# Splitting a tile's local-attention score matmuls around the first projection

**Profiler page.** The page is one execution under the profiler, slowest core; times in us unless marked ns, Lnnn a source line. Parts: engine busy times, 40 slices in busy tenths (PEclk is TensorE's granted clock), DMA queues, the critical chain, the costliest instruction groups (busy, mean ns, idle before and its releaser), DMA issues. The chain is left out here.

```text
span 2006.2 us, 60826 instructions
## 1 busy us (share of the span) xinstructions
PE 1859.7 (93%) x23634; PEld 1262.8 (63%) x23634; DVE 1591.3 (79%) x3047; ACT 1590.0 (79%) x4069; POOL 1371.3 (68%) x2364
## 2 busy tenths in 40 slices
PE   5899999768999999999999999999999999999984
PEld 4556556536667666666666676666666666666662
DVE  5566777668888888888888888888888888888862
ACT  3676666447888888988898888988889888988874
POOL 0465555368777777877778777777777777787750
PEclk9999999979999999999999999999999999999998
DMA  4200000010000100001000010000100000000000
GB/s 126 84 1 1 1 1 1 1 44 2 8 18 5 48 8 8 18 2 51 7 8 7 13 50 7 8 5 15 51 7 8 2 18 8 8 7 2 8 7 26
DMA packets 53046, 35.15 MB, mean 18 GB/s; under 512 B 35716, under 2 KB 48392, under 8 KB 51992
## 3 DMA queue, kind: packets, MB, share of 16 engines
q1 hardware_dynamic: 50152, 29.00, 5.1%
q10 hardware_dynamic: 2608, 2.26, 0.4%
HBM read 23.88 MB, written 1.09 MB: 12 GB/s over the span
## 5 line engine op out<-in xcount | busy, mean ns | idle before, releaser
L1408 DVE TENSOR_TENSOR b_rot<-bank,tab 128x1024 f32<-128x1024 f32 x384 | 457.9, 1211 | 112.0 <-ACT b_sq L1286 111.5
L1553 POOL TENSOR_TENSOR b_qk<-b_rot 128x512 f32<-128x512 f32 x384 | 482.1, 1277 | 49.5 <-DVE b_rot L1408 49.4
L1314 ACT ACTIVATE b_pr<-bank,b_nb,b_rn 128x64 f32<-128x64 f32 x1536 | 460.1, 419 | 0.0
L1081 PE MATMUL bank<-W,b_xT 128*128 128x512 f32 x768 | 411.8, 618 | 23.5 <-DVE b_rot L1408 18.7
L1158 PE MATMUL bank<-b_vo,b_zT 128*128 128x128 f32 x3072 | 358.9, 275 | 2.3 <-ACT b_gel L1322 2.3
L1158 PEld LDWEIGHTS bank<-b_vo,b_zT 128*128 128x128 f32 x3072 | 350.6, 192 | 3.9 <-issue 3.9
L1286 ACT ACTIVATE b_sq<-bank 128x512 f32<-128x512 f32 x384 | 224.0, 583 | 150.6 <-PE bank L1081 147.7
L1095 PEld LDWEIGHTS bank<-ident,b_qk 128*128 128x128 f32 x1536 | 191.7, 141 | 212.2 <-issue 202.2
L643 POOL TENSOR_TENSOR pr<-pr,rinv 128x128 f32<-128x128 f32 (+3 forms) x256 | 174.8, 719 | 141.5 <-DVE rinv L866 141.5
L1095 PE MATMUL bank<-ident,b_qk 128*128 128x128 f32 x1536 | 231.8, 274 | 7.1 <-POOL b_qk L1582 4.3
L1566 POOL TENSOR_TENSOR b_nt<-b_rn 128x32 f32<-128x32 f32 (+2 forms) x294 | 70.3, 239 | 238.9 <-DVE b_rn L1438 223.5
(11 more groups left out here) (175 smaller groups left out, 3017.8 us busy)
## 6 DMA issues: line engine op xcount, KB each, us to landing
W<-in_L_ffn_Wqkv SPq DMA_DIRECT2D x6, 1536.0 KB, 6.5
bias<-bias_rows SPq DMA_DIRECT2D x4, 1024.0 KB, 9.4
W<-in_L_ffn_Wo SPq DMA_DIRECT2D x6, 512.0 KB, 7.1
b_xs<-y SPq DMA_DIRECT2D x24, 128.0 KB
b_xs<-y SPq DMA_DIRECT2D x24, 127.0 KB
out<-x SPq DMA_DIRECT2D x4, 256.0 KB, 2.4
WF<-in_L_ffn_W SPq DMA_DIRECT2D x3, 341.0 KB
b_WF_odd<-in_L_ffn_W SPq DMA_DIRECT2D x3, 341.0 KB
```

Source lines behind the costliest of these rows:

```text
L1081: pe.matmul(PJ[j % 2][:, :], xT[:, WIN + t * P:WIN + (t + 1) * P], cols(W, i, WSZ, O_QKV + 512 * j, 512), start=True, stop=True).then_inc( ...
L1314: last = act.activation(pr[:, t % 2, q, e, :], SC[e][:, 2 * WIN * q:2 * WIN * (q + 1)], ACT.Exp, bias=nb[:, e, q:q + 1], scale=rn[:, t, h: ...
L1408: dve.tensor_tensor(rot2[:, j, :, :].rearrange("p k (h d) -> p k h d", d=DH), PJ[j % 2][:, :].rearrange("p (h d) -> p h d", d=DH).unsqueez ...
L1553: pool.tensor_tensor(halves(qk[:, t % 2, j, :]), halves(rot2[:, j, 0, :]), halves(rot2[:, j, 1, :])[:, :, ::-1, :], ALU.add).then_inc(adde ...
```

**Starting point.**

- median of 3 runs: 2011.15 us (2008.05 to 2012.25)
- profiled execution, its own time: 2008.05 us
- span of its trace: 2006.2 us
- TensorE matmul busy: 1859.7 us (93%)
- VectorE busy: 1591.3 us (79%)
- ScalarE busy: 1590.0 us (79%)
- GpSimd busy: 1371.3 us (68%)
- mean granted TensorE clock: 0.985

**Task.**

```python
def local_attention(q, k, v):           # w = WINDOW = 32, DIM_HEAD = 64, HEADS = 16
    ...
    bk2, bv2 = (look(bk), look(bv))     # own window and the one before: 64 keys
    ...
    mask = (it < jb) | (it > jb + w) | (jb == -1)
    sim = jnp.einsum('bhwie,bhwje->bhwij', bq, bk2) * QK_SCALE
    sim = jnp.where(mask, -jnp.finfo(sim.dtype).max, sim)
    attn = jax.nn.softmax(sim, -1)
    out = jnp.einsum('bhwij,bhwje->bhwie', attn, bv2)
...
for i in range(DEPTH):                  # DEPTH = 6
    x = attn_layer(shift_tokens(x), Wqkv[i], q_scale[i], k_scale[i], Wo[i]) + x
    x = ffn_layer(shift_tokens(x), ln_g[i], ln_b[i], W1[i], b1[i], W2[i], b2[i]) + x
```

**Change tried.** The function that issues the score matmuls takes a list of head pairs. It is called twice: with pairs 0 to 3 where it was called before, and with pairs 4 to 7 behind the first projection (j = 0) of the slot. The semaphore that tells of finished scores is raised behind the second half. The instructions are the same in kind and number; only TensorE's order is another. In one slot of four (t = 2), transposes for the FFN (turn_xn) stand between the first half and the projection.

```diff
@@ -1110,9 +1110,9 @@
-            def scores(i, t):
-
-                for q in range(PAIRS):
+            def scores(i, t, pairs):
+
+                for q in pairs:
                     for w in range(NWIN):
                         rows = slice(WIN * w, WIN * w + WIN)
                         at = t * P + w * WIN
@@ -1121,7 +1121,8 @@
                             last = pe.matmul(SC[e][rows, q * 2 * WIN:(q + 1) * 2 * WIN], qT[half, t % 2, q, rows],
                                              kT[half, q, at:at + 2 * WIN], start=False, stop=True,
                                              skip_group_check=True)
-                last.then_inc(s_mm, 1)
+                if pairs[-1] == PAIRS - 1:
+                    last.then_inc(s_mm, 1)
@@ -1227,11 +1228,13 @@
                 for j in range(4):
                     if live(i, t, 2) and j == 0:
                         mask_scores(*lagged(i, t, 2), full)
-                        scores(*lagged(i, t, 2))
+                        scores(*lagged(i, t, 2), (0, 1, 2, 3))
                     if t == 2 and j == 0 and live(i - 2):
                         turn_xn(i - 2, g)
                     if live(i):
                         project(i, t, j, full)
+                    if live(i, t, 2) and j == 0:
+                        scores(*lagged(i, t, 2), (4, 5, 6, 7))
                     if live(i, t, 1):
                         turn_qk(*lagged(i, t, 1), j, full)
                     if fold and j == 0:
```

**Forecast.** TensorE and ScalarE were taken to hold each other in the attention layers' 96 tiles. 72 x 0.25 + 24 x 0.05 = 19 us, some absorbed, gave 17 us more: 2028 us, range 2009 to 2041.

**After the run.** New time over old: 1.0089, so slower.

With the change the kernel takes 2028.05 us (median of 4 runs, 2026.42 to 2029.08) against 2009.79 us before, measured beside it: 1.0089 of the time before, 95% interval 1.0072 to 1.0107. That is 18 us slower. The two profiled executions took 2008.05 and 2031.48 us, 23 us apart, and 22 of these lie in the second stage: from the first mask matmul to the last one the trace has 1505.1 us before and 1527.3 us after.

What follows compares the result with a forecast made beforehand.

Steps and rivals of the forecast that it cites:

- the cost of a slot: Attention-layer tiles, three of four: 0.3 us added on TensorE less 0.05 us of slack, entered as 0.25 us in 72 tiles.
- the lead of the first square: ScalarE's first square can come up to 0.70 us sooner; lost at the second square, whose projection stands behind the same work.
- the slack: Ahead of ScalarE's second square: about 0.05 us, taken off the 0.3 us added in three tiles of four.
- The strongest opposing case: Second square comes early too: half of 0.70 us in 72 tiles gives 25 us back, 1986 us; chance of faster 0.17.
- The wait: First projection on TensorE stalls about 0.2 us until ScalarE has copied the first mixed bank.
- The turns: A second change from small tiles to full ones on TensorE, at the projection behind the scores, costs 0.1 us again.
- the slot with the FFN transposes ahead: Every fourth tile: transposes of the FFN input cover the bank copy, leaving 0.05 us in each of 24 tiles.
- The absorption: Over the whole kernel: some of the summed 19 us should be absorbed, so 17 us was forecast.

**Why the prediction was right, and where its sizes were off.**

The forecast was 2028 us, slower; measured were 2028.05 us, 1.0089 of the time before (1.0072 to 1.0107). Direction and mechanism held, but the exact hit is luck, the work of two errors that cancel: the cost of a slot was put at half of what it was, and the part of it that never reaches the end was put at 2 us where it was about 18. With only the first mended the same sum would have given about 2049 us, with only the second about 2012 (estimates from the figures below).

**The main cause** is that the scores now run in two pieces with full-size matmuls between them. With the wait for the mixed bank removed (ScalarE copies that bank first) the split still costs 1.0060 of the time before, while that copy order alone, with the scores in one piece, takes 0.9997. In the stage these are 13 of 22 us (each with about 2 us of a last slot in which the granted clock was at half for 3.4 us), in the slot of a batch's last tile (t = 3) 0.30 of 0.47 us. With the scores in three pieces instead of two the slots grow again, by 0.18 us at t = 2 and 3 and by less at t = 0 and 1.

The trace locates the 0.30 us: two pieces of 64 matmuls take 0.79 + 0.79 = 1.58 us from start to start where one of 128 took 1.42, the first projection holds the next instruction 1.06 us instead of 0.96, and the transposes behind the second piece 0.49 instead of 0.44 (medians of the t = 3 slots). Where nothing waits, the first full-size matmul starts 0.146 us behind the last small one, whether the piece has 32, 64, 96 or 128 matmuls, while within a piece they follow each other by 0.01 us on average; the split pays this a second time. The weights of the first transpose, which loaded 0.43 us ahead of its matmul while the projection ran, now load 0.01 us ahead.

The Trainium skill, in TensorEngine Tiling (Array Packing), Key Properties, says that a change of the tiling mode drains TensorE. The trace agrees in that time is lost at each change with no semaphore in it: 0.146 us from the last 64x32 matmul to the first 128x128 one, and 0.52 us from the second projection matmul to the first small one where the next full-size one came after 0.43. That it is draining which takes this time, no run here shows.

**The second cause** is that the first projection now waits for ScalarE's copy of the mixed bank. It starts 1.28 us behind the masks with the change and 1.12 us when the bank is copied sooner, so the wait is worth 0.16 us of a slot; in the stage it is 7 of 22 us (1527.3 against 1520.1). Moving the split point moves the wait and the time with it: with six of the eight head pairs ahead of the projection there is none and the kernel takes 1.0016 of the time before; with two pairs ahead the projection again starts at 1.28 us, its idle time is 0.49 us, and the kernel takes 1.0173. The split point also changes how the pieces run, so the 0.7% between six pairs ahead and four ahead are not all wait.

**That the lead of the first square is lost** was forecast, and it was: the first projection and ScalarE's square of it come sooner, but the second projection does not, and only 0.05 us of slack stood ahead of its square. The first square came 0.47 us sooner after the masks and the second 0.42 us later; but the slot grew by 0.47 us, as TensorE's work did, so the slack, which the forecast took off the cost of every slot, took nothing off. ScalarE's waits for projections and the FFN input fell by 45.6 us and its waits for the gelu and the transposed queries rose by 55.9 us. The strongest opposing case, that the second square would come early with the first and the kernel end at 1986 us, fails on this: the second projection stands behind all the same work on TensorE, now plus 0.47 us.

**The wait was forecast at 0.2 us**, from a copy that would end 1.23 us behind the masks and half of the scores that would end 1.04 us behind them. It is 0.16 us: the right term, a little too large, since half of the scores takes 0.79 us and not the 0.70 of the forecast.

**The turns were forecast at 0.1 us**, from the 1.12 us of a projection behind small matmuls against 1.02 elsewhere. That row shows the cost of going from small tiles to full ones once. The way back, the shorter pieces and the transposes' weights were not in it; together they are 0.30 us. So the sum for an ordinary slot, 0.25 us, was half of the 0.47 measured, and for the slot with the FFN transposes ahead, 0.05 us, a sixth of the 0.32 measured.

**The absorption was forecast at about 2 us**, and it was about 18: ordinary slots throughout would give 40 us, the stage grew by 22. About 8 us of the difference are in the five batches in which GpSimd builds the rotary tables of the next layer: TensorE waits there for GpSimd and VectorE anyway (1.72 us before, 0.88 after). In two of the five the clock helped as well: behind that wait the granted clock was at half (1.2 GHz) for 3.4 us before, and the value mix took up to 3.58 us instead of 2.00; with the change it stayed full. 3 us are in the last layer, where the t = 1 slots wait for VectorE's addition (0.84 us before, none after), and 4 in the two batches in which the pipeline fills, where TensorE waits for VectorE's rotary products (0.77 us in a slot before, 0.30 to 0.56 after). What TensorE loses ahead of such waits costs nothing. Some 2 us are no absorption but idle time that only the one trace of before has. The page of before has a sign of it, 11.5 us of idle time ahead of the value mix that VectorE's rotary products end.

**The late score semaphore**, which could have held up row maxima and exponentials, is no cause. The row maxima start 4.22 us behind the masks with the change and 4.69 us before it, since VectorE takes them behind the first rotary product, which came sooner. ScalarE's idle time before the exponentials is 0.5 us in the whole trace after.

```profile
1211.73 1.28 DVE L1469 TENSOR_REDUCE b_mx<-bank 128x8 f32<-128x512 f32 x2
```

```profile
1219.81 1.28 DVE L1472 TENSOR_REDUCE b_mx<-bank 128x8 f32<-128x512 f32 x2
```

These are VectorE's timelines before and after, in slots whose masks start at 1207.04 and 1215.59 us.

**What stays open**: how the 0.30 us divide between draining the array and reloading weights, which the modelled matmul ends don't tell, and what in the change, if anything, decides where the clock falls: in the trace of before it fell to half in two slots with a table build and with the change in the stage's last slot, 3.4 us each time.

**What to carry to other kernels.**

Count the changes between small and full tiles that a new order of matmuls makes, both ways, and price each from a place where the trace shows that very pair, together with the weight load that can no longer hide; one matmul that looks 0.1 us longer is only a part of it. Look also at what waits behind the place: with the second piece of scores moved behind transposes that wait for VectorE, its 0.79 us came on top in four slots, where it had filled the wait before. Before an instruction is moved ahead, look up what it waited for when that wait was free: the wait for a bank comes back as soon as the work that covered it is gone. And before a cost of one slot is multiplied by the number of slots, sort the slots by what ends them: here 22 of 40 us arrived.

**What the runs showed of the hardware that was not expected.**

The same 128 small fp32 matmuls (64x64, on 64x32 tiles) take a time that depends on how they are cut: a piece of 32 took 0.385 us from its start to that of the next instruction's matmul, 64 took 0.79, 96 took 1.10 and 128 took 1.42. Cut 96 and 32 they need 1.48 us, cut 64 and 64 they need 1.58 us. That is why six pairs and two cost only 0.22 us of a slot where four and four without a wait cost 0.30.

Two things make up these times (medians of 22 slots, read matmul by matmul). Each piece ends with the same 0.146 us from its last small matmul to the first full-size one. And a piece does not run evenly: its matmuls 1 to 16 and 17 to 32 take 0.13 to 0.14 us each, numbers 33 to 48 take 0.21, and the later sixteens 0.13 to 0.18. A piece of 32 ends ahead of the slow sixteen, and two pieces of 64 both have it. What makes these slower, no run here separates.
